# A graph attention layer on one core: the first stage with x loaded once and multiplied as two f32r parts

## What was changed

x is loaded once, in chunks of 640 nodes. ScalarE rounds each chunk to an f32r part, VectorE subtracts that from the chunk for a second f32r part, and both lie in the space of the later accumulator and of Q; the weights are split in the same way. K and V, and later Q, are each made by three products (high by high, high by low, low by high), K and V in 49 tiles of 128 nodes with five PSUM banks in turn. Targets, sources and biases of edges are one table, of which seven indirect transfers fetch joint rows. The neighbouring edges' nodes come from small products with shifted identity matrices instead of a way through DRAM; flags and tile numbers are transposed on chip before they are stored, and the flags stay on chip for the merge stage. GpSimd clears the accumulator in parts, as Q sets it free.

```diff
-        wkv = sb("wkv", [P, 2, 2 * DIM], f32)
-        wq = sb("wq", [P, 2, DIM], f32)
-        xc = sb("xc", [P, 2, 2, XW], f32)
+        acc_flat = t_acc[:].rearrange("p t c -> p (t c)")
+        x_hi = nc.alloc_sbuf_tensor_at("a_x_hi", [P, 2, XCOLS], f32r, offset=sbuf["acc_at"])
+        RAW, q_at = 3, sbuf["q_at"]
+        LO_AT = T_TILES * 3 * DIM * 2 - 2 * XCOLS * 4
+        x_lo = nc.alloc_sbuf_tensor_at("a_x_lo", [P, XCOLS, 2], f32r, offset=q_at + LO_AT)[:].rearrange("p n c -> p c n")
+        raw = [nc.alloc_sbuf_tensor_at(f"a_raw{n}", [P, 2, XCH], f32, offset=q_at + n * 8 * XCH) for n in range(RAW)]
+        w_raw = nc.alloc_sbuf_tensor_at("a_w_raw", [P, 2, 3 * DIM], f32, offset=q_at + RAW * 8 * XCH)
+        assert RAW * 8 * XCH + 24 * DIM <= LO_AT
...
+        w_hi = sb("w_hi", [P, 2, 3 * DIM], f32r)
+        w_lo = sb("w_lo", [P, 2, 3 * DIM], f32r)
         kvst = sb("kvst", [P, 5, KVC], f32)
-        kv_ps = [pb(f"kv_ps{n}", [P, 512], f32) for n in range(2)]
-        q_ps = [pb(f"q_ps{n}", [P, 512], f32) for n in range(3)] + kv_ps
-        q_two = [ps[:].rearrange("p (t n) -> p t n", t=2) for ps in q_ps]
+        q_rest = [sb(f"q_rest{n}", [P, 2, DIM], f32) for n in range(3)]
+        big_ps = [pb(f"big_ps{n}", [P, 512], f32) for n in range(5)]
+        q_two = [ps[:].rearrange("p (t n) -> p t n", t=2) for ps in big_ps]
...
-                    nc.gpsimd.indirect_dma_start(
-                        out=dst[:, c, :], out_offset=None, in_=dram[table],
-                        in_offset=bass.IndirectOffsetOnAxis(ap=edge_i[:, c:c + 1], axis=0)).then_inc(rows_in, 16)
-            nc.gpsimd.memset(t_acc[:], 0.0).then_inc(consts, 1)
-            pool.wait_ge(loc_ready, 1)
-            pool.dma_start(dram["loc"][1:TAB + 1, :].rearrange("(c p) e -> p c e", p=P), loc[:]).then_inc(loc_out, 16)
-            pool.dma_start(dram["loc"][0:1, :], guard[:]).then_inc(loc_out, 16)
-            pool.dma_start(dram["loc"][TAB + 1:TAB + 2, :], guard[:]).then_inc(loc_out, 16)
-            pool.wait_ge(loc_out, 48)
-            pool.dma_start(before[:], dram["loc"][0:TAB, P - 1:P].rearrange("(c p) o -> p (c o)", p=P),
-                           allow_slow_non_contiguous=True).then_inc(near_in, 16)
-            pool.dma_start(after[:], dram["loc"][2:TAB + 2, 0:1].rearrange("(c p) o -> p (c o)", p=P),
-                           allow_slow_non_contiguous=True).then_inc(near_in, 16)
-            pool.wait_ge(tabs_ready, 1)
+                nc.gpsimd.indirect_dma_start(
+                    out=edges[:, c].rearrange("p t e -> p (t e)"), out_offset=None, in_=dram["edges"],
+                    in_offset=bass.IndirectOffsetOnAxis(ap=edge_i[:, c:c + 1], axis=0)).then_inc(rows_in, 16)
+            pool.wait_ge(nq_ready, 1)
             pool.dma_start(dram["nq"].rearrange("(c p) e -> p c e", p=P), nq_s[:]).then_inc(tabs_stored, 16)
             for n in range(2):
+                pool.wait_ge(hot_ready, n + 1)
                 for g in range(3):
                     pool.dma_start(dram["hot"][n, g].rearrange("(c p) e -> p c e", p=P), hot[:, n, g]).then_inc(tabs_stored, 16)
-            pool.dma_start(dram["tile"].rearrange("o (c p) -> p (o c)", p=P), tile_i[:],
-                           allow_slow_non_contiguous=True).then_inc(tabs_stored, 16)
-            for n in range(4):
-                pool.dma_start(dram["flag"][n:n + 1, :].rearrange("o (c p) -> p (o c)", p=P), flag[:, n],
-                               allow_slow_non_contiguous=True).then_inc(tabs_stored, 16)
-            pool.wait_ge(tabs_stored, 16 * 12)
+            for part, (pairs, a, b) in enumerate(CLEAR):
+                pool.wait_ge(q_made, pairs)
+                nc.gpsimd.memset(acc_flat[:, a:b], 0.0).then_inc(cleared, 1)
+            pool.wait_ge(tabs_stored, 16 * 7)
...
+            for k in range(CHUNKS):
+                if k + RAW < CHUNKS:
+                    sp.wait_ge(x_high, k + 1)
+                    sp.wait_ge(x_low, k + 1)
+                    load_chunk(k + RAW)
+                for t in tiles_of(k):
+                    store(t)
...
+            def neighbours():
+                pe.wait_ge(ends_ready, 1)
+                for n, (far, at) in enumerate(((0, 1), (1, 0))):
+                    for m, first in ((2 * n, at), (2 * n + 1, far)):
+                        last = nc.tensor.matmul(near[:, n, :], shift[:, m, :], ends[:, n, first:first + CT],
+                                                start=(m % 2 == 0), stop=(m % 2 == 1))
+                last.then_inc(near_ready, 1)
...
+            def products(out, a, b, c0, cols):
+                for n, (x, w) in enumerate(((x_hi, w_hi), (x_hi, w_lo), (x_lo, w_hi))):
+                    for c in range(2):
+                        last = nc.tensor.matmul(out, x[:, c, a:b], w[:, c, c0:c0 + cols],
+                                                start=(n == 0 and c == 0), stop=(n == 2 and c == 1))
+                return last
...
+            for k in range(CHUNKS):
+                pe.wait_ge(x_high, k + 1)
+                pe.wait_ge(x_low, k + 1)
+                for t in tiles_of(k):
+                    if t >= 5:
+                        pe.wait_ge(kv_out, 2 * (t - 5) + 2)
+                    products(big_ps[t % 5][:], t * P, t * P + P, 0, 2 * DIM).then_inc(kv_made, 1)
+                if k == 4:
+                    pe.wait_ge(consts, 12)
+                    neighbours()
+                    pe.wait_ge(src_ready, 1)
+                if 5 <= k < 9:
+                    for c in range(2 * (k - 5), min(2 * (k - 5) + 2, CT)):
+                        turn_tables(c)
+            pe.wait_ge(flags_ready, 1)
+            nc.tensor.transpose(flag_ps, flag[:].rearrange("p n c -> p (n c)"), ident[:]).then_inc(flags_turned, 1)
+            for p in range(T_TILES // 2):
+                r = (KV_TILES + p) % 5
...
+                for m in range(2):
+                    a = (2 * p + m) * NT
+                    last = products(q_two[r][:, m, :], a, a + P, 2 * DIM, DIM)
+                last.then_inc(q_made, 1)
...
+            act.dma_start(last_i[:], dram["edges"][:, P - 1:P].rearrange("(c p) o -> p (c o)", p=P),
+                          allow_slow_non_contiguous=True).then_inc(last_in, 16)
+            act.wait_ge(w_in, 48)
+            nc.scalar.activation(w_hi[:], w_raw[:], ACT.Copy).then_inc(w_high, 1)
+            def high_x(k):
+                n = chunk_cols(k)
+                act.wait_ge(x_in[k % RAW], 16 * (k // RAW) + 16)
+                nc.scalar.activation(x_hi[:, :, k * XCH:k * XCH + n], raw[k % RAW][:, :, 0:n], ACT.Copy).then_inc(x_high, 1)
+            def evict(t):
+                r = t % 5
+                act.wait_ge(kv_made, t + 1)
+                if t >= 5:
+                    act.wait_ge(kv_stored[r], 16 * (t // 5))
...
+            high_x(0)
+            high_x(1)
+            for k in range(CHUNKS):
+                for n, t in enumerate(tiles_of(k)):
+                    evict(t)
+                    if n == 1 and k + 2 < CHUNKS:
+                        high_x(k + 2)
...
+                if p == 1:
+                    act.wait_ge(flags_copied, 1)
+                    act.dma_start(dram["flag"].rearrange("n (c p) -> (n c) p", p=P), flag_t[CT:5 * CT, :]).then_inc(tabs_out, 16)
+                    act.wait_ge(tile_done, 1)
+                    act.dma_start(dram["tile"].rearrange("o (c p) -> (o c) p", p=P), tile_t[:]).then_inc(tabs_out, 16)
...
+            def low_x(k):
+                n = chunk_cols(k)
+                dve.wait_ge(x_high, k + 1)
+                V.tensor_tensor(x_lo[:, :, k * XCH:k * XCH + n], raw[k % RAW][:, :, 0:n],
+                                x_hi[:, :, k * XCH:k * XCH + n], ALU.subtract).then_inc(x_low, 1)
...
+            low_x(1)
+            low_x(2)
+            dve.wait_ge(rows_in, 16 * CT)
             cube = [P, CT, P]
-            step(V.tensor_copy(src_f[:], src_i[:]))
-            step(V.tensor_copy(loc[:], dst_i[:]))
-            dve.wait_ge(made, done[0])
+            V.tensor_copy(src_f, src_i).then_inc(src_ready, 1)
+            step(V.tensor_copy(loc[:], dst_i))
             step(V.tensor_tensor(loc[:], loc[:], first_node[:].unsqueeze(2).to_broadcast(cube), ALU.subtract))
-            dve.sem_inc(loc_ready, 1)
+            dve.wait_ge(consts, 7)
+            step(V.tensor_copy(ends[:, 0, 1:CT + 1], loc[:, :, P - 1]))
+            V.tensor_copy(ends[:, 1, 0:CT], loc[:, :, 0]).then_inc(ends_ready, 1)
+            low_x(3)
...
+            low_x(6)
+            dve.wait_ge(hot_ready, 1)
+            for at, n, to, k in ((P - 1, 1, ROW_LAST, 7), (0, 0, ROW_FIRST, 8)):
...
+                low_x(k)
             split(1)
-            dve.sem_inc(tabs_ready, 1)
...
+            low_x(9)
...
-            for n in range(4):
-                sp.dma_start(flag_col[:, n], dram["flag"][n:n + 1, :].rearrange("o (c p) -> p (o c)", p=P),
-                             allow_slow_non_contiguous=True).then_inc(flag_in, 16)
...
```

(223 more changed lines are left out.)

54 lines of the change are left out of this document (29 added, 25 removed).

## The program it belongs to

```python
Q = (h @ Wq).reshape(n, H, HD)
K = (h @ Wk).reshape(n, H, HD)
V = (h @ Wv).reshape(n, H, HD)
score = jnp.einsum('ehd,ehd->eh', K[src], Q[dst]) / np.sqrt(HD) + edge_bias
m = jax.ops.segment_max(score, dst, num_segments=n)
ex = jnp.exp(score - m[dst])
denom = jax.ops.segment_sum(ex, dst, num_segments=n)
attn = ex / denom[dst]
out = jax.ops.segment_sum(attn[:, :, None] * V[src], dst, num_segments=n)
attn_out = out.reshape(n, DIM) @ Wp + bp
...
h1 = layer_norm(h + attn_out, ln1_g, ln1_b)
ffn_out = jax.nn.gelu(h1 @ W1 + b1, approximate=False) @ W2 + b2
return layer_norm(h1 + ffn_out, ln2_g, ln2_b)
```

## The kernel as it stood

| what | before |
|---|---|
| time, median of 3 runs (lowest to highest) | 2102.26 us (2099.06 to 2102.95) |
| time of the profiled execution | 2107.97 us |
| span of the profiled execution | 2106.2 us |
| TensorE busy in it | 1824.1 us (87%) |
| VectorE busy | 1645.8 us (78%) |
| ScalarE busy | 1060.2 us (50%) |
| GpSimd busy | 1147.5 us (54%) |
| mean granted TensorE clock, of full speed | 0.944 |
| moved by transfers | 305.88 MB, 145 GB/s |

### Profiler output for the unedited kernel

The page is one execution under the profiler, slowest core; times in us unless marked ns, Lnnn a source line. Parts: engine busy times, 40 slices in busy tenths (PEclk is TensorE's granted clock), DMA queues, the critical chain, the costliest instruction groups (busy, mean ns, idle before and its releaser), DMA issues. The chain is left out here.

```text
span 2106.2 us, 49129 instructions
## 1 busy us (share of the span) xinstructions
PE 1824.1 (87%) x9975; PEld 1214.5 (58%) x9975; DVE 1645.8 (78%) x3672; ACT 1060.2 (50%) x2573; POOL 1147.5 (54%) x1260
## 2 busy tenths in 40 slices
PE   7668599999999999999999999999974299999998
PEld 2226355555555555555555555555542299999997
DVE  2403588899899899899899899899866288888886
ACT  2224355555555555555555555555542155555554
POOL 6200456666666666666666666666621255555554
PEclk9878799999999999999999999999985599999999
DMA  4554556666666666666666666666634311111110
GB/s 163 140 126 142 144 163 185 188 183 188 188 174 191 179 191 185 181 190 185 178 186 188 178 186 189 179 188 187 177 103 126 118 38 47 49 44 44 47 49 23
DMA packets 165791, 305.88 MB, mean 145 GB/s; under 512 B 58580, under 2 KB 95270, under 8 KB 165765
## 3 DMA queue, kind: packets, MB, share of 16 engines
q0 software_dynamic: 72432, 238.98, 40.1%
q1 hardware_dynamic: 91733, 64.38, 10.9%
q10 hardware_dynamic: 1600, 2.23, 0.3%
HBM read 273.42 MB, written 32.08 MB: 145 GB/s over the span
## 5 line engine op out<-in xcount | busy, mean ns | idle before, releaser
L523 POOL DMA_INDIRECT b_kv<-d_kv,b_idx x880 | 848.3, 964 | 465.1 <-issue 254.4
L696 PE MATMUL b_o_ps<-b_xw,b_sum_w 128*128 128x264 f32 x1760 | 516.3, 417 | 25.7 <-ACT b_lanes L809 19.2
L809 ACT ACTIVATE b_lanes<-b_o_ps 32x264 f32<-32x264 f32 x880 | 325.1, 381 | 325.9 <-DVE t_acc L937 309.7
L649 PE MATMUL b_q_ps<-q_parts,b_pick_t 128*128 x2640 | 403.2, 283 | 51.8 <-issue 37.6
L649 PEld LDWEIGHTS b_q_ps<-q_parts,b_pick_t 128*128 128x128 bf16 x2640 | 256.6, 97 | 243.5 <-issue 167.8
L879 DVE TENSOR_TENSOR b_prod<-b_kv,b_q_ps 128x512 f32<-128x512 f32 x440 | 299.9, 682 | 123.8 <-DMA b_kv<-d_kv,b_idx 86.4
L696 PEld LDWEIGHTS b_o_ps<-b_xw,b_sum_w 128*128 128x128 f32 x1760 | 303.9, 192 | 135.7 <-issue 48.5
L925 DVE TENSOR_TENSOR b_xw<-b_kv,b_prob 128x528 f32<-128x528 f32 x440 | 312.8, 711 | 1.7 <-PE b_o_ps L705 1.1
L885 DVE TENSOR_REDUCE b_score<-b_prod 128x16 f32<-128x512 f32 x440 | 299.3, 680 | 3.9
L937 DVE TENSOR_TENSOR t_acc<-t_acc,b_o_ps 128x264 f32 x660 | 276.7, 419 | 9.5 <-PE b_o_ps L696 0.8
L783 ACT ACTIVATE b_pick_t<-b_hot_ps,b_one 128x512 bf16<-128x512 f32 x221 | 151.8, 687 | 132.3 <-PE b_hot_ps L667 110.4
(11 more groups left out here) (214 smaller groups left out, 2137.5 us busy)
## 6 DMA issues: line engine op xcount, KB each, us to landing
b_kv<-d_kv,b_idx POOLq DMA_INDIRECT x880
d_kv<-a_kvst SPq DMA_DIRECT2D x50, 253.9 KB
a_xc<-in_xT SPq DMA_DIRECT2D x20, 628.0 KB, 9.6
d_t<-t_acc SPq DMA_DIRECT2D x1, 6445.3 KB
n_t_in<-d_t SPq DMA_DIRECT2D x50, 128.9 KB
n_x_in<-in_x SPq DMA_DIRECT2D x50, 125.0 KB
out<-n_res SPq DMA_DIRECT2D x50, 125.0 KB
b_lanes<-d_nq SPq DMA_DIRECT2D x111, 32.2 KB
```

The costliest lines, as they stand in the source:

```text
L523: nc.gpsimd.indirect_dma_start(out=kv[:, q * BLK + j, :], out_offset=None, in_=dram["kv"], in_offset=bass.IndirectOffsetOnAxis(ap=idx[:, q ...
L649: last = nc.tensor.matmul(q_ps[pair % 2][:, j % 2, :], pick_t[:, q, j * P:(j + 1) * P], q_parts[:, bass.ds(tile[j % 2], 1), part * DIM:(pa ...
L696: last = nc.tensor.matmul(o_ps[j % 4][:, 0:XC], sum_w[:, j * P:(j + 1) * P], xw[:, j % 4, :], start=True, stop=j < BY_PE)
L809: nc.scalar.activation(lanes[96:P, j, :], o_ps[j % 4][96:P, 0:XC], ACT.Copy).then_inc(cut_copied, 1)
```

## Expected

It took TensorE's f32 products to pace the first stage, with transfers having room. 18 us start, 86 us K and V, 41 us Q and 3 us tail give 148, 81 less than 229; merge saves 4: 2018 us, range 1996 to 2048.

## On the chip

The kernel now needs 4.6% less time.

The changed kernel takes 2004.63 us (median of 4 runs, 2002.94 to 2005.8) against 2100.66 us (4 runs), 96.0 us less; the ratio is 0.9542 with a 95% interval of 0.9526 to 0.9559. The spans of the profiled executions, 2106.2 and 2003.9 us, lie 102.3 us apart, and their rows say where this sits. The first stage ends at 129.37 instead of 229.12 us, 99.75 us earlier. From there to the last addition into the accumulator it is 1337.2 against 1337.5 us, from there to the first node tile 96.8 against 99.7 us, and the node stage takes 440.5 against 439.9 us. So the gain is the first stage's, with 3 us from the merge stage.

A forecast was written before the change was run, and what follows sets the result against it.

The forecast's parts named there:

- the 2.6 us of a K and V tile: First stage, kernel before: TensorE passes 31 halves of f32 products in 20 us, four a tile, so about 2.6 us a tile.
- the transfer share of 0.45: First stage, kernel before, 40 to 60 us: transfer engines only 0.45 busy, at 159 GB/s.
- a transfer share of 0.66: First stage: about 397 KB stored and loaded per tile; 1.7 us a tile would need share 0.66, taken as likely.
- The stall of the kernel before near 100 to 120 us: First stage: 44 GB/s at share 0.68, ScalarE waiting 15.57 us for a K and V store behind four-byte writes.
- first products: Start of the first stage: first products at about 18 us, since weights must land and be split.
- 49 tiles of K and V: First stage: 49 K and V tiles at 1.75 us each, 86 us.
- 25 pairs of Q: First stage, Q products: 25 pairs of tiles at 1.65 us each, 41 us.
- tail: End of the first stage: 3 us, the last term of the 148 us sum.
- The merge stage: Merge stage: loses four four-byte loads, whose issue alone took 4.28 us; counted as 4 us.
- The feared side: First stage: chunks of x waiting for VectorE's table chain, 49 tiles at 4.3 us, about 2145 us; slower given 0.03.

## Review

### Why the prediction was right, and where its reasons were not

The main cause of the measured 96 us: in the kernel before, stores of K and V had 125 rows and ran on a third of the transfer engines. With each store cut into 112 and 13 rows, and nothing else changed, the kernel before took 0.9777 of its time, 47 us less; with tiles of 125 nodes put back alone, the changed kernel lost 42 us. Where only stores of 125 rows moved, the engines' share was 0.32, near five sixteenths, and the rate about 120 GB/s, so that a tile could leave every 2.2 us and no sooner. Stores of 128 rows alone moved 379 GB/s, at a share near 1, and a last store of 106 rows 32 GB/s, at a share of 0.13.

The Trainium skill says, on the page "DMA: Bandwidth & Descriptors" in the section "Why a DMA increments its semaphore by 16 and not by 1", that such a transfer goes to the largest number of engines up to 16 that divides the outermost size of both its sides: by it, 5 for 125 rows, 2 for 106, 16 for 128 or 112. The shares measured here agree with that, and so do the packets under way at a time, five with 125 rows and two with 106; which engines they were, no run here shows.

Point by point:

- The predicted time (2018 us, 1996 to 2048) and its direction were right: 2004.63 us. That the number came out was luck in part, as the next point shows.
- The step that failed: the prediction took the 2.6 us of a K and V tile as what TensorE needs for f32 products, and the transfer share of 0.45 as spare room on which a faster TensorE could draw. With the products put back to f32 alone, the changed kernel made a tile every 1.72 us and lost only 21 us. With its stores cut into 112 and 13 rows, the kernel before made one every 1.74 us, with f32 products as they were. And the spare room was not there for stores of 125 rows, whatever TensorE did. The step that 1.7 us a tile would need a transfer share of 0.66, and that this was likely, came true only because the change also moved to tiles of 128 nodes, to whose rows the prediction gave no part. With tiles of 125 nodes and everything else changed, the ratio is 0.9743, or 2047 us beside 2100.66 us: the far end of the range.
- The stall of the kernel before near 100 to 120 us was read rightly: five transfers of four-byte elements occupied the engines and moved little. Taking them out of the kernel before saved 18 us; putting them into the changed kernel cost 15.5 us.
- The terms that the prediction added up for the first stage: first products at 13 us, not 18; 49 tiles of K and V in 77 us, not 86 (1.58, not 1.75 us each); 25 pairs of Q in 36 us, not 41 (1.44, not 1.65 us each); tail 3 us, as said. The stage ended at 129 us, not 148, but the time is only 13 us under the forecast: the profiled executions lie further apart (102 us) than the timed ones (96 us), and the merge stage gave less than counted.
- The merge stage, which lost four four-byte loads of flags, gave 2.9 us where 4 were counted: the wait for flags fell only from 15.95 to 14.19 us, since the transfers of the row flags, which are left, ended last.
- The feared side, that x passes in order through ScalarE and VectorE, did not come: TensorE waited for VectorE's low part once, 5.9 us, at the start.

The parts, each put back alone in the kernel after: 42 us for the rows of a tile, 21 us for the products, 15.5 us for the four-byte stores, 8 us for x at hand early (this one near the edge of what the runs resolve; its trace shows 11 us). They add up to 87 of 96 us, but no run puts two back at once, so whether they add is not shown. What the joint gathers, the neighbours on chip, the five PSUM banks and x loaded once brought was not tried alone.

### What to carry to other kernels

Read transfers in slices shorter than one transfer: here a busy share that stood flat at a fraction of the engines, while an engine waited for those transfers, was a limit of the transfer's shape and not spare room. Give a large transfer rows that divide evenly over the engines (128 and 112 did here, 125 did not), or cut the odd rows off into a second transfer; here that one line in the old kernel was worth half of a rewrite. And before a pace is put down to an engine, look at the clock it was granted and at what it waits for: here a TensorE that waited for stores ran at a mean granted clock of 0.91, was 76% busy, and looked like the limit.

### What the runs showed of the hardware that was not expected

- 253.9 KB in 125 rows left the chip in 2.2 us, at 118 GB/s; stores of 128 rows went at 379 GB/s where they moved alone, and one of 106 rows at 32 GB/s. Three rows more made stores three times as fast.
- Loads of x, behind such stores in the same queue, took 12.9 us to land in the median (20 to 80 us), and 4.5 us once each store was cut into 112 and 13 rows.
- Five transfers of 3.5 KB in four-byte elements, 17.5 KB in all, held the engines at a share of 0.97 to 1.34 and all movement at 26 to 65 GB/s for 15 us, and the mean granted clock of an idle TensorE fell to 0.58 in the meantime.
- In the merge stage VectorE's addition of the last rows took 6.26 us before and 3.03 us after, the scan behind it 1.98 us before and 6.16 us after. Each slow one began while a subtraction of GpSimd ran and ended 1.8 to 2.0 us after that had ended (addition before, 1597.22 against 1595.27 us; scan after, 1497.59 against 1495.75 us), about as long as the scan takes alone: as if VectorE had stood still until then. No run tries this.
